# VectorE's and ScalarE's loops over tile pairs written out in a recommendation-tower kernel

**Trace summary.** One profiled execution on the slowest core, in us unless ns is written; L12 is line 12 of the kernel. 1 busy time (PEld: TensorE's weight loads), 2 busy tenths in 40 slices (PEclk: granted clock), 3 DMA queues, 4 the chain that ended last, 5 costly groups with the idle time before them and its releaser, 6 DMA issues.

```text
span 927.6 us, 18302 instructions
## 1 busy us (share of the span) xinstructions
PE 898.5 (97%) x3600; PEld 659.4 (71%) x3600; DVE 782.0 (84%) x2420; ACT 658.2 (71%) x2224; POOL 720.7 (78%) x408
## 2 busy tenths in 40 slices
PE   4899999999999999999999999999999999999998
PEld 1476777777777777777677777777777777777674
DVE  6878889888888988888988888988888888988882
ACT  1476777777777777777777777677777777777663
POOL 6777888877888888888888888887876777777661
PEclk9999999999999999999999999999999999999999
DMA  8221122211112222111222111122111111112000
GB/s 312 53 58 32 46 57 56 57 50 39 41 38 57 56 57 53 37 41 39 57 56 57 51 37 41 42 57 56 54 51 38 38 34 54 54 54 54 1 1 0
DMA packets 34022, 47.86 MB, mean 52 GB/s; under 512 B 11201, under 2 KB 13809, under 8 KB 33874
## 3 DMA queue, kind: packets, MB, share of 16 engines
q1 hardware_dynamic: 30322, 45.76, 17.4%
q0 software_dynamic: 3680, 1.89, 1.3%
HBM read 9.00 MB, written 0.00 MB: 10 GB/s over the span
## 4 chain that ended last, share of the span: by engine, by line
PE 83%; DVE 11%; issue 5%; DMA 1%; DVEq 0%; SPq 0%; ACT 0%
PE bank L885 23%; PE bank L887 22%; PE bank L886 22%; PE acc L870 10%; DVE acc_v L701 5%; PE x_bank L824 1%; DVE z L647 1%; PE acc L864 1%; PE bank L949 1%; DMA k_of_sb<-in_k_of 1%; DVE rows L595 1%; DVE acc_v L696 1%; DVE rolled L585 1%; PE bank L793 0%; DVE few L654 0%
## 5 line engine op out<-in xcount | busy, mean ns | idle before, releaser
L390 POOL TENSOR_TENSOR acc_p<-acc_p,terms 128x1024 f32<-128x1024 f32 x223 | 535.5, 2401 | 151.9 <-ACT terms L517 148.4
L701 DVE SCALAR_TENSOR_TENSOR acc_v<-bank,scale,acc_v 128x128 f32<-128x128 f32 x1984 | 535.6, 342 | 115.3 <-PE bank L887 114.0
L517 ACT ACTIVATE terms<-bank,scale 128x128 f32<-128x128 f32 x1792 | 487.3, 383 | 195.2 <-PE bank L887 195.1
L885 PE MATMUL bank<-w_hi,cur_hi 128*128 128x512 f32 x1024 | 460.0, 449 | 8.0 <-DVE acc_v L701 6.4
L887 PE MATMUL bank<-w_hi,cur_lo 128*128 128x512 f32 x1024 | 405.7, 396 | 0.0
L886 PE MATMUL bank<-w_lo,cur_hi 128*128 128x512 f32 x1024 | 405.1, 396 | 0.0
L885 PEld LDWEIGHTS bank<-w_hi,cur_hi 128*128 128x128 f32 x1024 | 192.9, 188 | 95.4 <-issue 29.6
L886 PEld LDWEIGHTS bank<-w_lo,cur_hi 128*128 128x128 f32 x1024 | 193.2, 189 | 68.0 <-issue 29.7
L887 PEld LDWEIGHTS bank<-w_hi,cur_lo 128*128 128x128 f32 x1024 | 192.8, 188 | 46.1
L870 PE MATMUL acc<-z,w 128*128 128x512 f32 x256 | 130.6, 593 | 4.2 <-DVE z L647 4.2
L647 DVE TENSOR_TENSOR z<-rolled,x_bank 128x512 f32<-128x512 f32 (+1 forms) x155 | 104.9, 677 | 1.7 <-issue 0.3
(11 more groups left out here) (82 smaller groups left out, 288.6 us busy)
## 6 DMA issues: line engine op xcount, KB each, us to landing
rolled<-x_rep SPq DMA_DIRECT2D x496, 64.0 KB
rolled<-x_rep SPq DMA_DIRECT2D x31, 192.0 KB
w<-in_w SPq DMA_DIRECT2D x1, 2048.0 KB, 12.9
w_top_sb<-in_w_top SPq DMA_DIRECT2D x2, 512.0 KB, 13.1
next_rows<-in_tbl,next_ids POOLq DMA_INDIRECT x64, 2.4
small_ids<-in_small_ids SPq DMA_DIRECT2D x1, 832.0 KB, 5.0
rows<-in_tbl,ids_sb POOLq DMA_INDIRECT x51, 2.6
small_rows<-in_small_rows SPq DMA_DIRECT2D x1, 704.0 KB, 9.9
```

The source lines that it names most:

```text
L390: nc.gpsimd.tensor_tensor(acc4_p[:, par], acc4_p[:, par], terms[:, place], ALU.add).then_inc(s_added_p, 1)
L517: last = nc.scalar.activation(dest[:, c, hh], bank[:, N2 * hh:N2 * (hh + 1)], ACT.Copy, scale=scale[:, par, h, d:d + 1])
L701: nc.vector.scalar_tensor_tensor(out=total, in0=src, scalar=x_h, in1=total, op0=ALU.mult, op1=ALU.add).then_inc(s_added_v, 1)
L885: nc.tensor.matmul(bank[:], hi, w2_hi[:, g], start=True, stop=False)
```

**Timings so far.**

- Time, median of 3 runs: 930.71 us (930.61 to 931.05)
- The profiled execution: time, span: 929.39 us, 927.6 us
- TensorE busy: 898.5 us (97%), 3600 matmuls
- TensorE weight loads: 659.4 us (71%)
- VectorE busy: 782.0 us (84%), 2420 instructions
- ScalarE busy: 658.2 us (71%), 2224 instructions
- GpSimd busy: 720.7 us (78%), 408 instructions
- Granted TensorE clock: 0.996 of full speed

**Reference program.**

```python
B, F, D = 512, 32, 32
e = jnp.stack([tbl_f[ids[:, f]] for f in range(32)], axis=1)   # (B, F, D)

x0 = prev = e
outs = []
for W in (filter_0, filter_1):          # (1, 32*32, 128), (1, 32*128, 128)
    z = jnp.einsum('bhd,bmd->bhmd', x0, prev)
    b, h, m, d = z.shape
    z = z.reshape(b, h * m, d)
    cur = jax.nn.relu(jnp.einsum('bpd,pn->bnd', z, W[0]))
    prev = cur
    outs.append(cur)
z = jnp.sum(jnp.concatenate(outs, axis=1), axis=-1)      # (B, 256)

h = jnp.concatenate([z, dense_ctx], axis=1)              # (B, 272)
h = jnp.maximum(h @ W_top1 + b_top1, 0.0)                # (B, 512)
h = jnp.maximum(h @ W_top2 + b_top2, 0.0)                # (B, 256)
y = h @ W_top3                                           # (B, 1)
```

**Change tried.** The helper that ran the pairs no longer opens a loop on the engine. Python's loop now writes out all 17 pairs from -1 to 15, for VectorE and for ScalarE. Every pair number is a constant, so wait values and addresses are constants too. TensorE, GpSimd and SyncE keep their loops. Operations, waits and their order stay.

```diff
-        def over_pairs(eng, pair_of_tiles):
-
-            pair_of_tiles(-1)
-            pair_of_tiles(0)
-            with eng.Fori(1, LAST) as pair:
+        def over_pairs(pair_of_tiles):
+
+            for pair in range(-1, LAST + 1):
                 pair_of_tiles(pair)
-            pair_of_tiles(LAST)
...
-            over_pairs(act, pair_of_tiles)
+            over_pairs(pair_of_tiles)
...
-            over_pairs(dve, pair_of_tiles)
+            over_pairs(pair_of_tiles)
```

**Effect.** Run time went down by 1.1%.

The kernel takes 920.73 us (918.9 to 921.15, 5 runs), against 930.71 us before: 10.0 us less, a ratio of 0.989 with a 95% interval of 0.9874 to 0.9905.

The account below looks back on a forecast made before the run. The prediction took TensorE, busy 97% of the span, to bound the kernel. Half of the jumps' 2.5 us on VectorE, 1.2 us, came off 930.7 us, giving 929.5 us, range 926.3 to 932.3 us.

Parts of the forecast that it names:

- the gap of the jump: VectorE's jump back between pairs: some 0.18 us per iteration, 2.5 us over 14, of which half, 1.2 us, was counted.
- the subtractions that come clear of GpSimd's work: VectorE's subtractions: a few may move clear of GpSimd and finish in 0.68 us; only lengthened the range.
- the register operations behind the waits: VectorE's register arithmetic for waits and addresses: seemed hidden, eight accumulations taking 2.14 to 2.16 us looped, 2.15 us written out.
- short waits for VectorE's accumulations: TensorE's losses where loops run: 27.0 us over 57 waits at weight loads, which a leaner VectorE program could win.
- lateness: VectorE's subtraction after the boundary, 2.39 us in the loop against 0.68 us in the tail, taken as VectorE being late already.
- ScalarE's jumps: ScalarE's loop: it waits for TensorE in most tiles, so removing its jumps gives nothing.
- Instructions that come in once each: Written-out instructions, used again now, must come from memory once each; both engines might pause 0.3 us more in 14 pairs.
- The rival of a slower kernel: Pauses for instructions in 14 pairs where TensorE waits for both engines: 934.9 us; a slower kernel was given 0.17.

**Why the prediction was wrong.**

The forecast was 929.5 us in a range of 926.3 to 932.3 us; measured were 920.73 us. The step that failed is the sum: it priced only the gap of the jump, and put at nothing both the subtractions that come clear of GpSimd's work and the register operations behind the waits. The runs showed that these two are the gain, and that the gap costs nothing by itself.

The main cause of the gain is a meeting of two engines that falls away. In each tile VectorE subtracts one SBUF tensor from another shortly before GpSimd starts its fold, two adds of SBUF tensors. With the loop's jump back to its start VectorE came 0.2 us later, the subtraction met the fold in 8 tiles and took 2.27 to 2.41 us in place of 0.68 us, and TensorE then waited for VectorE. Written out, VectorE finishes the subtraction before the fold in seven of the eight. With the written-out program and a useless copy that delays VectorE by 0.33 us at each pair's start, the 8 long subtractions were back and the kernel took 928.02 us, 7.3 us more than without. With a copy that delays it by 0.13 us and leaves the subtraction ahead of the fold, it took 920.47 us, no more than without. VectorE alone written out gave the whole gain, 920.35 us.

The second cause is a register operation that waits for TensorE's signal in front of the accumulations. With the loops kept, and VectorE's waits put in an order that takes that operation out of the way, the kernel took 927.32 us, 2.8 us less than the 930.1 us of the kernel before beside it.

That 7.3 and 2.8 us make the 10.0 us is partly luck, as these medians come from different sets of runs and each kernel's runs spread over 2 to 3 us. The traces divide it better. From the first multiplication of tile 3 to that of tile 30, where every trace has a granted clock of 1.00, the kernel before took 728.17 us, the one with the waits in another order 726.27 us, the one after 720.09 us, and the one with the copy of 0.33 us 727.28 us. Of the 8.1 us gained there, 1.9 us go with the order of waits and 6.2 us with the meetings. With the loops kept and the gathers moved so that most meetings fell away, the gain was only 4.5 us (925.61 us), as that kernel kept an early meeting and made a worse one, a subtraction of 3.16 us in a tile that took 28.09 us in place of 26.55 us.

Point by point:

- *TensorE bounds the kernel, and short waits for VectorE's accumulations are what can be won.* Right. These waits at the weight loads fell from 27.0 to 15.7 us, and TensorE was busy 97% of the span after, too.
- *The computed wait values are hidden, as eight accumulations take the same 2.15 us in the loop and out of it.* This step failed. It looked at a group once it had started, where each register operation runs beside the accumulation ahead of it. At the start of a group, behind the wait for TensorE, nothing covers it: the accumulation started 0.52 us after the last matmul's start in the loop and 0.44 us after it written out. TensorE lost 0.2 us by it in each pair of tiles in which no long subtraction came (53.44 against 53.25 us).
- *The jump costs VectorE 0.18 us per pair, and half of it reaches the end, 1.2 us.* The size of the gap was right, the price was not, and this step failed too. With that gap still there and only the waits reordered, two tiles without gathers took 53.23 us, as without loops. The gap itself cost TensorE nothing; half of it was a guess.
- *A few subtractions may move clear of GpSimd's work.* This was the right mechanism, named, but left out of the sum and given to the range alone. It was the largest term, and leaving it out is the main failure. An undisturbed subtraction would have ended 0.14 us into the fold; it took 2.39 us in place of 0.68 us, in 8 tiles. Seven of them came clear, at 0.94 to 0.96 us of TensorE's time each, by the written-out program with and without the copy (two tiles in 54.19 against 53.23 us). The trace of the kernel before had both numbers, the overlap of 0.14 us and the gap of 0.2 us, and it showed what a meeting costs, since two tiles took 54.23 us with one and 53.44 us where the fold came earlier. The forecast read the 2.39 us against the 0.68 us of the last tile as lateness; it was the meeting, since the loop's own subtractions took 0.68 us in every second tile with gathers.
- *ScalarE's jumps give nothing.* Right. With ScalarE alone written out the ratio was 1.0, with VectorE alone the time was 920.35 us.
- *Instructions that come in once each could make the engines pause.* It did not happen. The rival of a slower kernel, 934.9 us, falls with it. The instruction queue moved 0.39 MB in place of 0.11 MB, and VectorE's idle time still ended almost wholly on TensorE (117.3 of 118.6 us in front of its accumulations). The Trainium skill, in "Runtime: NRT & Kernel Launch", section "Instruction fetch mechanics", says that the engine's sequencer streams a long program by itself and that the cost of a block's boundary is mostly hidden. The trace agrees.

Why a subtraction of 0.68 us takes 2.39 us beside the fold: what is shown is which operations stretch and when they end. The subtraction and the fold both read two tensors of SBUF, while VectorE's accumulations and products, with one operand in a PSUM bank, kept their 0.26 us and 0.68 us under GpSimd's adds. In the traces of all kernels here 136 subtractions took over 0.8 us, and 135 of them end 0.54 to 0.56 us after the end of one of GpSimd's adds, whether they were recorded to start before that add or in it. The Trainium skill, in "SBUF — State Buffer", section "Who interferes with whom", states that a VectorE instruction with two SBUF inputs contends with a GpSimd instruction that reads SBUF, and that one with at most one SBUF input, outside the two-port modes, does not. It calls the shared ports an exclusive lock. The trace agrees on which operations stretch (the subtraction, and `sum_p` at 0.84 in place of 0.41 us when the fold was moved), and the ends fit a wait for GpSimd's add. The same section says that the order of issue decides who is blocked. That order can't be read off the recorded starts, since the stretched subtraction is shown to start 0.54 us ahead of the fold; why it lost stays open.

**What to carry to other kernels.**

Look for operations of VectorE and GpSimd that both read two SBUF tensors and lie a few tenths of a microsecond apart: a small slip decides whether they meet, and the meeting can cost many times the slip (here a delay of 0.33 us made 0.95 us in each pair that had a meeting, and nothing in the others). In a loop on the engine, order the waits so that the signal of the bounding engine is the last one waited for, by the operation that uses it and not by a register or semaphore instruction ahead of it; that took 2.8 us off this kernel with its loops kept. A group's length says nothing on the latency of its start; measure from the releasing instruction's start.

**What the runs showed of the hardware that was not expected.**

- Which instruction waits for TensorE's signal moved the start behind it by 0.08 us, on both engines. For VectorE the written-out form was the quicker (0.44 against 0.52 us). For ScalarE it was the slower one, 0.51 against 0.43 us: in the loop its ACTIVATE waits for TensorE itself, with the other counts waited for ahead of it, and written out a semaphore instruction ahead of the ACTIVATE waits for TensorE, and the ACTIVATE for another count. For ScalarE that didn't reach the time: with it alone written out the kernel took 929.04 us, against 929.65 us.
- A copy of 64 columns is recorded with 0.21 us but delayed the next operation by only 0.13 us, and one of 256 columns with 0.41 us delayed it by 0.33 us. Here the recorded length overstates by 0.08 us what an operation costs a busy engine.
- In the last tile TensorE waited for VectorE for 2.22 us before and 2.26 us after. Behind that wait the granted clock fell in the profiled execution before, to a mean of 0.58 over 4 us, partly at the level of 1.2 GHz, and stayed at 1.00, or 2.4 GHz, in the one after. From the first multiplication of the last tile to the end the span took 45.9 us before and 44.6 us after, so this makes 1.3 us of the two spans' difference of 10.5 us. It doesn't follow the change: the same fall stands in the profiled executions of both written-out kernels with a copy, and not in the one with ScalarE alone written out. Windows of before, then after (span of the window, busy times, clock):

```profile
885.00:889.50 4.50, 2.28 (x11) 1.52 (x9) 4.50 (x9) 2.18 (x8) 3.42 (x3) 1.00 0.00 0
...
891.00:895.00 4.00, 4.00 (x12) 3.17 (x11) 2.00 (x9) 1.83 (x8) 2.23 (x1) 0.58 0.00 0
```

```profile
876.00:880.50 4.50, 2.24 (x10) 1.54 (x9) 4.50 (x10) 2.17 (x8) 3.42 (x3) 1.00 0.00 0
...
882.00:886.00 4.00, 4.00 (x18) 3.01 (x17) 2.71 (x11) 3.37 (x14) 2.39 (x1) 1.00 0.00 0
```
